# Feed-forward: the first spread of the gates between the two halves of the third pair's up projection

## The diff under test

`up` is divided into its two halves. In the general step the first spread of the gates, which stood ahead of the third pair's up projection (pair number 2), stands between the gate half and the value half. Everything else, first_step too, keeps its order.

```diff
-            def up(s, p, c):
+            def up_gate(s, p, c):
                 n, b = chunk(s, c), buf(p, c)
 
                 pe.wait_ge(prod_ready, n - 1 + CREDIT[prod_ready])
                 cols = slice(c * P, (c + 1) * P)
                 split_mm(pe, PG[b][:, :], R["wg_hi"][:, cols], R["wg_lo"][:, cols], xh[p][:, :], xl[p][:, :], True, True)
+
+            def up_value(s, p, c):
+                b, cols = buf(p, c), slice(c * P, (c + 1) * P)
                 split_mm(pe, PU[b][:, :], R["wu_hi"][:, cols], R["wu_lo"][:, cols], xh[p][:, :], xl[p][:, :], True, True)\
                     .then_inc(up_ready, 1)
+
+            def up(s, p, c):
+                up_gate(s, p, c)
+                up_value(s, p, c)
...
                 gates_turn(s, p)
                 if not first:
                     down(s - 1, 3)
+                up_gate(s, p, 2)
                 gates_spread(s, p, 1)
-                up(s, p, 2)
+                up_value(s, p, 2)
                 if not last:
                     routing.router(pe, s + 1, 1 - p, PS)
```

## The computation

```python
def _expert(xf, w1, w3, w2):
    return jax.nn.silu(xf @ w1) * (xf @ w3) @ w2
logits = xf @ router_w + router_b
topk_vals, topk_idx = jax.lax.top_k(logits, BEST_K)          # 2 of 8 experts
sparse = jnp.full_like(logits, -jnp.inf)
sparse = sparse.at[jnp.arange(T)[:, None], topk_idx].set(topk_vals)
gates = jax.nn.softmax(sparse, axis=-1)
routed = jax.vmap(_expert, in_axes=(None, 0, 0, 0))(xf, routed_w1, routed_w3, routed_w2)
routed_out = jnp.einsum('etd,te->td', routed, gates)
shared_out = jax.vmap(_expert, in_axes=(None, 0, 0, 0))(xf, shared_w1, shared_w3, shared_w2).sum(axis=0)
return (routed_out + shared_out).reshape(B, S, D)
```

## Baseline

| | |
|---|---|
| time, median of 3 runs | 435.69 us (435.58 to 435.81) |
| the profiled execution: its own time, its span | 436.11 us, 434.3 us |
| busy in the span: TensorE, VectorE, ScalarE, GpSimd | 93%, 77%, 62%, 53% |
| one step of the first feed-forward, from 60.77 to 74.64 us | 13.87 us |
| busy in that step: TensorE, VectorE, ScalarE, GpSimd | 13.83, 12.10, 8.70, 8.81 us |
| granted TensorE clock in that step | 1.00 |
| all of TensorE's waits before up projections for the first product (line 498) | 2.2 us in 2 waits, the longest 1.2 us |

### One profiled run, no edit

How to read it: one execution, slowest core, us unless ns; L and a number is a source line. 1 busy time by engine, 2 the same in 40 slices (tenths; PEclk the granted TensorE clock), 3 DMA queues, 4 the chain that set the end, 5 groups by cost and what they waited for, 6 DMA issues and landing times. The chain is left out here.

```text
span 434.3 us, 9273 instructions
## 1 busy us (share of the span) xinstructions
PE 404.0 (93%) x2654; PEld 325.6 (75%) x2654; DVE 335.2 (77%) x1179; ACT 267.8 (62%) x559; POOL 229.6 (53%) x268
## 2 busy tenths in 40 slices
PE   5788999999986969999999999999699999999995
PEld 2566778787764857889898888888577878778873
DVE  5799898888967574868668696957659888898863
ACT  3655666656665474777595958687346665666562
POOL 1475656656571435628272735545135665656552
PEclk9999999999998997999999999999789999999998
DMA  8500000000000000000000000000000000000001
GB/s 213 147 4 1 0 2 0 0 0 0 0 1 2 0 0 2 2 2 2 0 0 0 0 0 0 0 0 2 2 0 0 28 24 0 24 24 24 0 26 48
DMA packets 14569, 6.31 MB, mean 15 GB/s; under 512 B 4984, under 2 KB 14416, under 8 KB 14544
## 3 DMA queue, kind: packets, MB, share of 16 engines
q1 hardware_dynamic: 14112, 5.93, 5.1%
q10 hardware_dynamic: 432, 0.09, 0.1%
HBM read 3.92 MB, written 2.10 MB: 14 GB/s over the span
## 5 line engine op out<-in xcount | busy, mean ns | idle before, releaser
L371 POOL TENSOR_TENSOR ffn_hl<-ffn_h,ffn_hh 128x512 fp32r<-128x512 f32 x78 | 101.0, 1294 | 73.0 <-ACT ffn_hh L421 73.0
L415 ACT ACTIVATE ffn_sil<-bank 128x512 f32<-128x512 f32 x80 | 47.8, 598 | 79.3 <-PE bank L77 79.3
L421 ACT ACTIVATE ffn_hh<-ffn_h 128x512 fp32r<-128x512 f32 x80 | 50.2, 627 | 7.1 <-DVE ffn_h L506 4.4
L498 DVE TENSOR_TENSOR ffn_pr<-ffn_sil,bank 128x512 f32<-128x512 f32 x64 | 43.3, 676 | 6.6 <-ACT ffn_sil L415 6.6
L506 DVE TENSOR_TENSOR ffn_h<-ffn_pr,bank 128x512 f32<-128x512 f32 x64 | 43.6, 681 | 4.7 <-issue 1.8
L1413 ACT ACTIVATE m_XB<-m_xdt 32x128 f32<-32x128 f32 x128 | 39.3, 307 | 1.6
L75 PE MATMUL bank<-ffn_hh,wd_hi 128*128 128x512 f32 x80 | 36.3, 454 | 4.0 <-POOL ffn_hl L371 4.0
L1274 POOL TENSOR_TENSOR m_rstd<-m_ve,const 128x4 f32<-128x4 f32 x8 | 8.3, 1038 | 58.7 <-DVE m_ve L1575 58.7
L75 PE MATMUL bank<-ffn_xh,wg_hi 128*128 128x512 f32 x80 | 32.9, 412 | 4.3 <-DVE ffn_h L498 2.2
L76 PE MATMUL bank<-ffn_xl,wu_hi 128*128 128x512 f32 x80 | 31.9, 399 | 0.0
L77 PE MATMUL bank<-ffn_xh,wg_lo 128*128 128x512 f32 x80 | 31.9, 399 | 0.0
(11 more groups left out here) (242 smaller groups left out, 1144.6 us busy)
## 6 DMA issues: line engine op xcount, KB each, us to landing
X<-L_attn_u SPq DMA_DIRECT2D x8, 256.0 KB, 4.7
out<-X SPq DMA_DIRECT2D x8, 256.0 KB, 2.3
const<-constants SPq DMA_DIRECT2D x1, 414.0 KB
wg_in<-L_ffn_routed_w SPq DMA_DIRECT2D x1, 256.0 KB, 4.1
wu_in<-L_ffn_routed_w SPq DMA_DIRECT2D x1, 256.0 KB, 4.2
wd_in<-L_ffn_routed_w SPq DMA_DIRECT2D x1, 256.0 KB, 4.0
wo_rows<-L_attn_W_out SPq DMA_DIRECT2D x1, 128.0 KB
rbc<-L_attn_W_in SPq DMA_DIRECT2D x5, 8.0 KB
```

Source lines behind the costliest of these rows:

```text
L371: pool.tensor_tensor(hl[c][:, :], h[c][:, :], hh[c][:, :], ALU.subtract).then_inc(hl_ready, 1)
L415: act.activation(sil[b][:, :], PG[b][:, :], ACT.Silu).then_inc(sil_ready, 1)
L421: act.activation(hh[c][:, :], h[c][:, :], ACT.Copy).then_inc(hh_ready, 1)
L498: dve.tensor_tensor(out[:, :], sil[b][:, :], PU[b][:, :], ALU.mult).then_inc(prod_ready, 1)
```

## A guess before measuring

TensorE was taken to bound the feed-forward steps, busy 13.83 of 13.87 us. Fourteen steps' 4.3 us less 0.2 us gave 4.1 us, from 435.69 to 431.6 us, range 430.6 to 433.4.

## Timing with the edit

The kernel needs nearly the same time, 0.35% less.

| | before | after |
|---|---|---|
| time, median of 22 runs each | 436.18 us (434.82 to 442.03) | 434.56 us (433.35 to 437.70) |
| ratio, with its 95% interval | | 0.9965 (0.9949 to 0.9982) |
| span of the profiled execution | 434.3 us | 432.7 us |

A forecast was written before the change was run, and what follows sets the result against it.

The forecast's parts named there:

- The wait at the first spread goes, by three gate matmuls put into it.: Before the first spread TensorE waits for ScalarE's copy; three gate matmuls, 0.69 us, fill it, removing 0.31 us a step.
- The later spread doesn't delay the gating product.: The first spread ends 0.48 us later, near 64.4, but VectorE's gating product starts at 64.75, behind earlier VectorE work.
- the strongest way to the other side: The later spread delays the gating product; VectorE passes 0.48 us on in 14 steps: 438.1 us; chance of slower 0.04.
- The router comes 0.31 us earlier and VectorE's later work comes along.: After the gating product VectorE waits 0.77 us for the router, which comes 0.31 us earlier, taking VectorE's later work along.
- The smaller risk that the prediction named: VectorE, with only half a microsecond left, or ScalarE's order gives back part of the gain: 433 us; no separate chance.
- Fourteen steps at 0.31 us, 4.3 us.: The wait occurs 15 times over both feed-forwards; fourteen of them give 0.31 us each, 4.3 us.
- 0.2 us lost in the opening step of the second feed-forward.: There the third pair's gate half waits for the first product and the spread comes behind it: 0.2 us off.
- VectorE would not become the limit.: In the feed-forward steps VectorE's 0.77 us wait for the router is slack that keeps it from becoming the limit.

## Looking back

### Why the prediction was right in its direction and wrong in its size

The main cause of the measured outcome: in twelve of the fifteen changed steps (the steady ones, between the first and the last of a feed-forward) the 0.31 us that TensorE won at the first spread of the gates was given back at the fourth spread of the same step, where it loses 0.34 instead of 0.05 us in the step shown. VectorE's comparison of the logits, which stands between, starts 0.29 us earlier but cannot end before GpSimd's subtraction of the low part of pair 1, and takes 1.01 instead of 0.73 us. The step stays at 13.86 us. With that subtraction moved ahead of the norm's power on GpSimd, the changed kernel's step falls to 13.59 us and the kernel to 0.989 of the time before (0.9829 to 0.995); the same move without the change gives 0.9995 (0.9962 to 1.0028). With VectorE's third-pair gated product put ahead of the comparison and GpSimd left as it was, the changed kernel's step is 13.60 us. What the change did gain, 1.1 us of the trace's 1.6, came almost all from the two closing steps (0.31 us each) and the opening step of the second feed-forward (0.28 us).

- **The wait at the first spread goes, by three gate matmuls put into it.** Right. Matmuls run 0.23 to 0.24 us apart through the place, and the spread starts 0.93 us after the last matmul of the down projection, behind the copy. What failed is what the wait was taken to be: a loss that lengthens the step.
- **The later spread doesn't delay the gating product.** Right: it starts 2.59 us into the step in both kernels. So the strongest way to the other side, VectorE passing the delay on, didn't occur.
- **The router comes 0.31 us earlier and VectorE's later work comes along.** This is the step that failed. The router came 0.30 us earlier, but the comparison a few instructions behind it was tied to GpSimd. VectorE's idle time ahead of the router was taken for its slack; it fell from 0.77 to 0.47 us, and the difference became a longer comparison. The hint stood in the trace of the kernel before: the comparison took 0.73 us with GpSimd at work and 0.17 us where GpSimd was idle, and each of the long ones ended within 0.06 us of the end of a subtraction on GpSimd. Another hint was the wait of the fourth spread's weight load for the gated product, 0.21 to 0.23 us in ten of the twelve steady steps (0.54 and 0.30 in the others): it cost TensorE only 0.05 us in the step shown, but it was a sign that the way through VectorE was already as long as the one through TensorE. The smaller risk that the prediction named, VectorE giving back a part of the gain for want of time (433 us), had the place right; but nearly all came back in these steps, and through GpSimd's hold.
- **The loop behind it.** The up projection of pair 1, just ahead of the gates' transposes, releases ScalarE, which takes the silu, the copy of the gates and the high part of pair 0 one behind the other. That releases GpSimd's low part of pair 0, behind which stand the norm's power (1.01 us with 0.43 us of small work behind it) and the low part of pair 1; that holds the comparison, behind which stand the gated products. The second of them leads to the low part of pair 2, which holds the second comparison (0.35 us before, 0.33 after); the third releases the fourth spread, behind which stands the next step's work. None of it passes through the wait at the first spread. That wait was TensorE's idle time beside a loop of almost the same length: taken away alone, it gives 0.19 us in eleven of the steady steps together, and with GpSimd's subtraction moved ahead as well 3.3 us.
- **Fourteen steps at 0.31 us, 4.3 us.** The count was mis-sized, not the 0.31: the two closing steps, which have no routing and so no comparison, kept 0.31 us each (from the transposes of the gates to those behind the last down projection 13.61 instead of 13.92 us in the first feed-forward, to the end of the kernel 17.25 instead of 17.56 us in the second); eleven of the twelve steady steps kept 0.19 us together.
- **0.2 us lost in the opening step of the second feed-forward.** Wrong in sign: the interval fell from 13.77 to 13.49 us. The gate half didn't wait for the first product there: its first matmul (318.89) starts 0.35 us after the first of the four transposes (318.54), right behind them. TensorE's two waits for that product in the kernel before, 2.2 us together, end at 16.05 and 34.88 us, both in the first feed-forward.
- **VectorE would not become the limit.** In its own work it didn't: its order of instructions was kept and its busy time was 12.30 us in a 13.59 us step once GpSimd's order was exchanged. What limits is not how much VectorE has to do but when it is let.

The Trainium skill, in the page "SBUF — State Buffer", section "SBUF: two separate sides", says that VectorE and GpSimd share a pair of ports by an exclusive lock, which a VectorE operation with two SBUF inputs needs against a GpSimd operation that reads SBUF, and that whoever starts first has it for the whole instruction. The comparison (two SBUF inputs) agrees: it ends 0.04 to 0.06 us after the subtraction that started before it. It agrees too that the gating product, which has one input in PSUM, started at 64.33 during the subtraction from 63.62 to 64.90 and took its usual 0.69 us, and that a comparison which started at 323.03 in the changed kernel, 0.06 us before a subtraction, took only 0.19 us, while the instruction behind it, which also has two SBUF inputs, took 1.17 instead of 0.19 us and ended 0.05 us after that subtraction. It does not agree for GpSimd's power on four elements a partition, which held no such instruction (the last section has one).

Of the 1.6 us between the two traces 0.40 lie ahead of the first changed step and 0.11 between the end of the first feed-forward and the second, where the change doesn't act. So the changed steps account for 1.1 us; whether the rest of the 1.62 us between the medians of 22 runs belongs to the change isn't shown.

### What to carry to other kernels

Before a wait is priced as a gain, follow the release that comes next behind it: a wait at another engine's product that is already non-zero is a sign that the two ways are about equally long; here neither gave anything alone. Read the duration of a small VectorE instruction beside GpSimd's timeline: where it is several times its usual one and ends with a GpSimd instruction, suspect that its end is GpSimd's; here an earlier start of 0.29 us became a duration 0.28 us longer. Busy time doesn't show such holds: VectorE counted 12.72 us busy and TensorE 13.79 us in a step whose work fits into 13.59 us.

### What the runs showed of the hardware that was not expected

A VectorE instruction on 32 elements a partition, 0.17 to 0.19 us alone, takes up to 1.17 us beside a GpSimd subtraction of 512 (the comparison up to 1.03 us), and the waiting counts as busy. Not every GpSimd instruction holds VectorE so: beside the power on GpSimd (from 71.91, 1.04 us, line 297, four elements a partition) the comparison of the keys, which reads two SBUF tiles too, took its usual 0.19 us. Timeline of the kernel before:

```profile
71.91 1.04 POOL L297 TENSOR_TENSOR ffn_ed<-const,ffn_dm 128x4 f32<-128x4 f32 x1 [0.80 <-DVE ffn_dm L214]
...
72.19 0.19 DVE L205 TENSOR_TENSOR ffn_one<-ffn_key,ffn_km 128x32 f32<-128x32 f32 x1
```

With the shorter steps the granted TensorE clock was lower at the beginning of the Mamba block. Windows of the kernel before, and of the changed kernel with VectorE's gated product put ahead of the comparison (columns as above, the clock ahead of the last two):

```profile
130.00:180.00 50.00, 41.84 (x299) 34.37 (x298) 32.09 (x133) 27.31 (x58) 19.74 (x31) 0.90 0.01 1
```

```profile
130.00:180.00 50.00, 45.61 (x301) 38.34 (x302) 32.75 (x133) 27.32 (x58) 20.72 (x32) 0.80 0.01 1
```

At 1.00 the clock is 2.4 GHz, and matmuls of 512 columns start 0.23 us apart. From 132 to 140 us of the second trace it is 0.50, 1.2 GHz, and they start 0.43 us apart (137.28 to 137.71); so 0.80 is a mix of the two. The stretch from the eighth step's transposes to the first ones of the second feed-forward took 203.53 us there, 201.88 before: 1.65 us of the 3.4 won in the steps, in this trace. The same window shows 0.73 in the profiled execution of the other kernel with shorter steps (the change with GpSimd's subtraction moved ahead) and 0.90 in those of the three other kernels, whose steps stayed as they were.

In the totals a low clock goes with a long time. Of 19 executions of the kernel before, the five with a mean granted clock of 0.957 took 438.70 us and more, the five at 0.984 took 435.23 to 435.68 us. Thirteen of these 19 lie at 0.972 to 0.984, while nine of the ten with the gated product put ahead lie at 0.949 to 0.964; that goes with the gain missing in their median. Whether the denser feed-forward lowers the clock was not tried, and stays open: with GpSimd's subtraction moved ahead, three of five executions had 0.972 to 0.984.
